# A graph network in one launch: four units' attends between a score and a turn, the last set turned on TensorE, the last layer's first ring loads ahead of the attention's end

### What is the reference?

```python
x = _layernorm(x + _L0_gnn_ref(x, adj, ...))   # agg = adj @ x, message, GRU cell
x = _layernorm(x + _L1_gnn_ref(x, adj, ...))   # normalised adjacency @ (x @ W) + b
# layer 2: attention of every node to its neighbours, H = 4 heads of C = 32
attn = jnp.einsum('nhc,mhc->hnm', q, k) / np.float32(np.sqrt(C))
neg = jnp.where(mask[None], -jnp.inf, attn)            # mask = adj == 0
e = jnp.where(mask[None], 0.0, jnp.exp(neg - m))
alpha = e / denom
out = jnp.einsum('hnm,mhc->hnc', alpha, v)             # then a gate against x @ Ws + bs
# layer 3: hyperbolic layer
mv = mobius_matvec(weight, x, C_IN); h = proj(mobius_add(proj(mv), hyp_bias))
xt = logmap0(h); support_t = adj @ xt                  # then exp, relu, exp maps
```

### Which lines change?

Attends of four units move from behind a turn to between a score and a turn (`ATTEND_LAG` 7 to 8). The unit copies on VectorE fall from 34 to 28 a chunk, those of ScalarE rise by as many, and exponentials are placed anew. The very last set's units 14 and 15 are turned by TensorE and copied like the others, so that the last group's store and loads are gone. The last layer's loads of slots 0 to 3 are issued once the last even set is turned, ahead of the attention's end. In the last layer two turns of an aggregate are a slot later. `OUT_AT` and `X3_AT` move by one unit.

```diff
-ATTEND_LAG = 7
+ATTEND_LAG = 8
-VECTOR_PLACES = (3, 6)
-VECTOR_ALSO = (8, 12, 25, 27, 29, 33, 48, 58, 60, 61, 66, 75, 85, 87, 89, 90, 91, 105, 106, 109, 116, 120, 122, 124)
-VECTOR_NOT = (6, 22, 35, 67, 115, 118)
+VECTOR_PLACES = (6,)
+VECTOR_ALSO = (3, 9, 17, 21, 23, 25, 37, 49, 53, 58, 61, 64, 81, 82, 84, 89, 90, 103, 109, 114, 119, 121, 125)
+VECTOR_NOT = (22, 54, 118)
...
-OUT_AT = 6
+OUT_AT = 7
...
-X3_AT = 57
+X3_AT = 58
...
+GROUP_SETS = CHUNKS * SPC - 1
+LAST_UNITS = [k for k in range(UPC - UPS, UPC) if k % UPS in BLOCK_TURN_AT]
+def is_block_turned(c, k):
+    return k % UPS in BLOCK_TURN_AT and (c * UPC + k) // UPS < GROUP_SETS
...
                 for st in range(SPC):
                     g = c * SPC + st
-                    store_group(g, 0)
+                    if g < GROUP_SETS:
+                        store_group(g, 0)
-                    load_group(g, 0)
+                    if g < GROUP_SETS:
+                        load_group(g, 0)
...
+                if c == CHUNKS - 1:
+                    load_ring(2, 0, True, range(4))
                 load_residuals(c)
...
             load_xt()
-            load_ring(2, 0, True)
+            load_ring(2, 0, True, range(4, SLOTS))
...
                     if k % 2 == 0 and ahead:
                         scores(*ahead, False)
-                    if not is_block_turned(k):
+                    if (k - ATTEND_LAG) % ATTEND_BATCH == 0:
+                        for a in range(k - ATTEND_LAG, k - ATTEND_LAG + ATTEND_BATCH):
+                            if a >= 0:
+                                attend(c, a, first)
+                            elif not first:
+                                attend(c - 1, UPC + a, False)
+                    if not is_block_turned(c, k):
                         turn_unit(c, k, first)
...
-                    if (k - ATTEND_LAG) % ATTEND_BATCH == 0:
-                        for a in range(k - ATTEND_LAG, k - ATTEND_LAG + ATTEND_BATCH):
-                            ...
                 if last_chunk:
-                    for a in range(UPC - 1 - ATTEND_LAG + ATTEND_BATCH, UPC):
+                    for a in range(UPC - ATTEND_LAG, UPC):
                         attend(c, a, first)
...
-            turns = {3: {5: 1}, 4: {2: 2, 5: 3}, 5: {1: 4}, 6: {1: 5}, 7: {1: 6}}
+            turns = {3: {5: 1}, 4: {2: 2, 6: 3}, 5: {2: 4}, 6: {1: 5}, 7: {1: 6}}
...
-                    if k in BY_VECTOR:
+                    if k in BY_VECTOR or (last_chunk and k == LAST_UNITS[0]):
                         copy_unit(c, k, first)
```

More of the change, by code:

```diff
@@ L49 @@
 ATTEND_BATCH = 4
-ATTEND_LAG = 7
+ATTEND_LAG = 8
 BLOCK_TURN_AT = {14: 3, 15: 5}
 GROUPS = ((14, 15),)
-VECTOR_PLACES = (3, 6)
-VECTOR_ALSO = (8, 12, 25, 27, 29, 33, 48, 58, 60, 61, 66, 75, 85, 87, 89, 90, 91, 105, 106, 109, 116, 120, 122, 124)
-VECTOR_NOT = (6, 22, 35, 67, 115, 118)
-EXP_MOVED = {1: 2, 5: 7, 9: 8, 17: 19, 21: 24, 25: 26, 29: 28, 33: 34, 37: 39, 41: 42, 45: 44, 49: 51, 57: 59, 65: 67, 69: 71, 73: 74, 77: 75, 81: 82, 85: 87, 89: 88, 93: 90, 97: 98, 101: 102, 105: 106, 109: 108, 117: 119, 121: 122}
+VECTOR_PLACES = (6,)
+VECTOR_ALSO = (3, 9, 17, 21, 23, 25, 37, 49, 53, 58, 61, 64, 81, 82, 84, 89, 90, 103, 109, 114, 119, 121, 125)
+VECTOR_NOT = (22, 54, 118)
+EXP_MOVED = {1: 3, 5: 7, 13: 12, 21: 22, 29: 28, 37: 39, 45: 44, 49: 51, 53: 54, 57: 58, 61: 60, 69: 70, 73: 74, 77: 76, 81: 83, 85: 84, 89: 87, 93: 90, 101: 103, 105: 106, 109: 108, 113: 114, 121: 122, 125: 124}
 SCORE_LEAD = 13
@@ L105, in __call__ @@
         return c * len(self.names) + self.names.index(name) + 1
-def is_block_turned(k):
-    return k % UPS in BLOCK_TURN_AT
-PE_UNITS = [k for k in range(UPC) if not is_block_turned(k)]
+GROUP_SETS = CHUNKS * SPC - 1
+PE_UNITS = [k for k in range(UPC) if k % UPS not in BLOCK_TURN_AT]
+LAST_UNITS = [k for k in range(UPC - UPS, UPC) if k % UPS in BLOCK_TURN_AT]
+def is_block_turned(c, k):
+    return k % UPS in BLOCK_TURN_AT and (c * UPC + k) // UPS < GROUP_SETS
 def pe_turns(g):
-    return g // UPC * len(PE_UNITS) + sum(k < g % UPC for k in PE_UNITS)
-def block_turns(g):
-    return g // UPS * len(BLOCK_TURN_AT) + sum(u < g % UPS for u in BLOCK_TURN_AT)
+    return g // UPC * len(PE_UNITS) + sum(k < g % UPC for k in PE_UNITS) + sum(
+        (CHUNKS - 1) * UPC + k < g for k in LAST_UNITS)
 def group_of(k):
@@ L143, in __init__ @@
         for k in range(UPC):
-            if not is_block_turned(k):
+            if k in PE_UNITS:
                 self.uses.append(("unit", k))
@@ L173, with unit_bank, last_bank_before @@
 TURN_BANKS = TurnBanks()
+LAST_USE = TURN_BANKS.uses.index(("unit", PE_UNITS[-1]))
 LAST_BLOCK_CHUNK = CHUNKS - BLOCK // CHUNK
+def unit_bank(k):
+    if k in LAST_UNITS:
+        return TURN_BANKS.BANKS[(LAST_USE + 1 + LAST_UNITS.index(k)) % len(TURN_BANKS.BANKS)]
+    return TURN_BANKS.bank(("unit", k))
+def last_bank_before(k):
+    return TURN_BANKS.uses[LAST_USE + 1 + LAST_UNITS.index(k) - len(TURN_BANKS.BANKS)][1]
 BY_VECTOR = [k for k in PE_UNITS if (k % 16 in VECTOR_PLACES or k in VECTOR_ALSO) and k not in VECTOR_NOT]
@@ L364, in _, with load_ring @@
         def _(sp):
-            def load_ring(layer, c, first, slots=SLOTS):
-                for s in range(slots):
+            def load_ring(layer, c, first, slots=range(SLOTS)):
+                for s in slots:
                     turn = layer * CHUNKS + c
@@ L375, in load_ring @@
                         for i, group in enumerate(GROUPS):
-                            sp.wait_ge(blocks_turned[i], sets * len(group))
+                            sp.wait_ge(blocks_turned[i], GROUP_SETS * len(group))
                     if not first:
@@ L459, in load_xt @@
                 for i in range(len(GROUPS)):
-                    sp.wait_ge(group_out[i], 16 * CHUNKS * SPC)
+                    sp.wait_ge(group_out[i], 16 * GROUP_SETS)
                 for i in range(len(SPILLED)):
@@ L684, in turn_bank, with wait_for_copy @@
                     pe.wait_ge(att_act, AA(c - chunks - 1, {"x3": "x3_t", "mx": "mx"}[prev[0]]))
+            def wait_for_copy(c, k):
+                if k in LAST_UNITS:
+                    if k == LAST_UNITS[0]:
+                        pe.wait_ge(unit_copied_dve, CHUNKS * len(BY_VECTOR) + 1)
+                    else:
+                        pe.wait_ge(unit_copied_act, CHUNKS * len(BY_SCALAR) + 1)
+                elif k in BY_VECTOR:
+                    pe.wait_ge(unit_copied_dve, c * len(BY_VECTOR) + BY_VECTOR.index(k) + 1)
+                else:
+                    pe.wait_ge(unit_copied_act, c * len(BY_SCALAR) + BY_SCALAR.index(k) + 1)
             def turn_unit(c, k, first):
@@ L689, in turn_unit @@
                     pe.wait_ge(exp_ready, (c * SPC + st) * H + H)
-                turn_bank(c, first, ("unit", k))
-                b_ = TURN_BANKS.bank(("unit", k))
+                if k in LAST_UNITS:
+                    wait_for_copy(c, last_bank_before(k))
+                else:
+                    turn_bank(c, first, ("unit", k))
+                b_ = unit_bank(k)
                 for h in range(H):
@@ L701, in attend @@
                     pe.wait_ge(rows_act, TA(c * TPC + t - 1, "copied"))
-                if is_block_turned(k):
+                if is_block_turned(c, k):
                     i = group_of(k)
                     pe.wait_ge(group_landed[i], 16 * (P // C) * ((c * UPC + k) // UPS + 1))
-                elif k in BY_VECTOR:
-                    pe.wait_ge(unit_copied_dve, c * len(BY_VECTOR) + BY_VECTOR.index(k) + 1)
                 else:
-                    pe.wait_ge(unit_copied_act, c * len(BY_SCALAR) + BY_SCALAR.index(k) + 1)
+                    wait_for_copy(c, k)
                 for h in range(H):
                     to = bank[h * C:(h + 1) * C, 7, st * P:(st + 1) * P]
-                    if is_block_turned(k):
+                    if is_block_turned(c, k):
                         to = to.rearrange("c (q r) -> c q r", q=P // C)
@@ L939, in copy_unit @@
                         act.wait_ge(gcn_x2_out, 16 * CHUNKS)
-                act.activation(turned[k % TURNED], bank[:, TURN_BANKS.bank(("unit", k)), :],
+                act.activation(turned[k % TURNED], bank[:, unit_bank(k), :],
                                ACT.Copy).then_inc(unit_copied_act, 1)
@@ L998, in attention @@
                         block_weights(c, k // UPT)
-                    if k in BY_SCALAR:
+                    if k in BY_SCALAR or (last_chunk and k == LAST_UNITS[1]):
                         copy_unit(c, k, first)
@@ L1242, in copy_unit @@
                         dve.wait_ge(gcn_x2_out, 16 * CHUNKS)
-                dve.tensor_copy(turned[k % TURNED], bank[:, TURN_BANKS.bank(("unit", k)), :]).then_inc(unit_copied_dve, 1)
+                dve.tensor_copy(turned[k % TURNED], bank[:, unit_bank(k), :]).then_inc(unit_copied_dve, 1)
             def turn_blocks(c, k):
@@ L1342, in attention @@
                     for u, place in BLOCK_TURN_AT.items():
```

(6 more changed lines are left out.)

### What did one profiled run look like?

One profiled execution on the slowest core, in us unless ns is written; L12 is line 12 of the kernel. 1 busy time (PEld: TensorE's weight loads), 2 busy tenths in 40 slices (PEclk: granted clock), 3 DMA queues, 4 the chain that ended last, 5 costly groups with the idle time before them and its releaser, 6 DMA issues. The chain is left out here.

```text
span 1818.2 us, 40352 instructions
## 1 busy us (share of the span) xinstructions
PE 1750.4 (96%) x14992; PEld 1154.3 (63%) x14992; DVE 1256.0 (69%) x2454; ACT 959.6 (53%) x1456; POOL 897.4 (49%) x849
## 2 busy tenths in 40 slices
PE   7999999999997999999999999999999999799996
PEld 3444444444443888888788887888888888444442
DVE  4777775222225899999999999999999999201322
ACT  0110111000103888899899898988988989211101
POOL 0111110111124655778788788787796886341111
PEclk9999999999998999999999999999999999899998
DMA  9866765899997545445454454454454542797891
GB/s 372 319 222 249 266 247 214 288 341 388 378 366 230 177 154 162 147 151 172 135 161 153 155 160 152 152 171 144 158 164 158 164 152 89 299 393 276 286 330 63
DMA packets 139356, 397.96 MB, mean 219 GB/s; under 512 B 16304, under 2 KB 67248, under 8 KB 114608
## 3 DMA queue, kind: packets, MB, share of 16 engines
q1 hardware_dynamic: 118224, 357.88, 56.3%
q10 hardware_dynamic: 18720, 30.42, 4.6%
q0 software_dynamic: 2240, 7.34, 1.3%
HBM read 333.71 MB, written 61.87 MB: 218 GB/s over the span
## 5 line engine op out<-in xcount | busy, mean ns | idle before, releaser
L928 ACT ACTIVATE arena<-arena,small 128x2048 f32<-128x2048 f32 x256 | 512.2, 2001 | 3.2 <-DVE small L1228 3.2
L693 PE MATMUL bank<-ident,arena 128*128 128x128 f32 x3584 | 474.1, 273 | 2.9 <-DVE arena L1272 2.0
L693 PEld LDWEIGHTS bank<-ident,arena 128*128 128x128 f32 x3584 | 418.2, 140 | 69.5 <-DVE arena L1243 3.1
L558 PE MATMUL bank<-arena,stat_s 128*128 128x512 f32 x1008 | 443.1, 596 | 11.6 <-DMA arena<-adj_cols 7.5
L940 ACT ACTIVATE arena<-bank 128x512 f32<-128x512 f32 x624 | 351.3, 596 | 94.7 <-PE bank L693 91.3
L666 PE MATMUL bank<-k,parts 128*128 128x512 f32 x1024 | 372.3, 446 | 12.1 <-DVE small L1228 8.7
L558 PEld LDWEIGHTS bank<-arena,stat_s 128*128 128x128 f32 x1008 | 190.3, 191 | 239.3 <-issue 237.9
L716 PE MATMUL bank<-arena,stat_x 128*32 128x128 f32 x8192 | 276.7, 276 | 3.0 <-DMA arena<-group_dram 3.0
L716 PEld LDWEIGHTS bank<-arena,stat_x 128*32 128x32 f32 x8192 | 208.0, 109 | 58.1 <-issue 50.9
L558 PE MATMUL bank<-arena,stat_x 128*128 128x512 f32 x512 | 228.9, 598 | 11.6 <-DMA arena<-adj_cols 9.3
L1243 DVE COPY arena<-bank 128x512 f32<-128x512 f32 x272 | 181.9, 676 | 30.8 <-PE bank L693 30.6
(11 more groups left out here) (155 smaller groups left out, 1433.4 us busy)
## 6 DMA issues: line engine op xcount, KB each, us to landing
arena<-adj_cols SPq DMA_DIRECT2D x190, 1024.0 KB, 6.2
stat_s<-adj SPq DMA_DIRECT2D x85, 512.0 KB, 4.6
group_dram<-stat_s SPq DMA_DIRECT2D x64, 512.0 KB, 3.1
arena<-group_dram SPq DMA_DIRECT2D x256, 128.0 KB, 2.8
arena<-adj SPq DMA_DIRECT2D x43, 512.0 KB, 4.7
parts<-q_dram SPq DMA_DIRECT2D x128, 64.0 KB, 2.3
k_dram<-arena ACTq DMA_DIRECT2D x28, 256.0 KB, 6.9
q_dram<-arena ACTq DMA_DIRECT2D x28, 256.0 KB, 11.8
```

Of the source, the lines that this page charges most:

```text
L558: mm_ = pe.matmul(bank[:, to, :], stat[:, jt, :], ring[:, s, j, :], start=(jt == 0), stop=(jt == TILES - 1))
L693: last = pe.transpose(bank[:, b_, h * P:(h + 1) * P], cols[:, st % SETS, h, u * P:(u + 1) * P], ident[:, :])
L928: act.activation(cols[:, s_, h, :], cols[:, s_, h, :], ACT.Exp, bias=shift[:, t % 2, 1, i:i + 1], scale=-1.0, accum_out=blocksum[:, t % 2, ...
```

### What were the times without the change?

| | |
|---|---|
| median of 3 runs | 1819.52 us |
| the profiled execution: its time, its span | 1819.84 us, 1818.2 us |
| busy, whole span: PE, DVE, ACT, POOL | 96%, 69%, 53%, 49% |
| busy in 1400 to 1500 us (attention): PE, DVE, ACT | 98.90, 95.41, 91.39 us of 100 |
| attention: waits of PE of which the trace names the releaser, 660 to 1530 us | 5.3, 2.0, 2.0 us |
| VectorE copies of units (L1243), ScalarE copies (L940) | 272 at 676 ns, 624 at 596 ns |
| start of a score to start of the batch of attends behind it | 1517.62 to 1518.26 us |
| TensorE's last turn of the attention ends | 1557.90 us |
| turn of a unit's pair (8 transposes), batch of 4 units' attends | 1.03 us, 1.08 us busy |
| last group: issue of its store and of its loads | 1552.77, 1556.99 us |
| last layer's first ring loads: issue | 1562.80 us |
| granted clock, 1560 to 1570 us, 1570 to 1580, 1580 to 1590 | 0.69, 0.80, 1.00 |
| granted clock, 1700 to 1720 us, 1720 to 1740 | 0.91, 1.00 |
| DMA, 1560 to 1570 us | 90% busy, 313 GB/s |

### What was expected?

The prediction took TensorE to set the pace in all three places: 1819.5 - 11.5 (attention's end) - 4.5 (late turn) - 13 (attention's order) = 1790.5 us, with a range of 1779 to 1805 us.

### Faster or slower?

New time over old: 0.984, so faster.

The kernel with the change takes 1790.46 us (median of 4 runs, 1790.08 to 1791.75) against 1819.63 us (median of 4 runs, one more than in the table ahead), a ratio of 0.984 (95% interval 0.982 to 0.986): 29 us less, the time that was forecast. The profiled executions span 1788.6 and 1818.2 us, 29.6 us apart.

A forecast was written before the change was run, and what follows sets the result against it.

The forecast's parts named there:

- The attention's end: End of the attention into the last layer: 3.0 + 7.5 + 2.0 - 1.0 = 11.5 us saved.
- the last group's trip to DRAM and back: Attention's end: TensorE's 3.00 us wait for the last group goes, for one pair of turns of about 1.0 us.
- the early loads: Last layer's ring slots 0 to 3 load from about 1547 us, before TensorE needs them near 1561; 7.5 us wait goes.
- The clock behind the wait: Last layer's first slot after the wait: 8 records in 5.46 us at a lower granted clock, against 3.47; 2.0 us saved.
- The late turn in the last layer: Turn waiting 3.42 us for an aggregate, plus about 1.5 us of clock dip; next turn becomes as tight, so 4.5 us saved.
- The attention: New order saves 0.08 us a batch, about 20 us over 256 batches; waits for copies take part back, 13 us counted.
- The strongest other side: Attention: fuller ScalarE makes TensorE wait 0.3 us a batch, 77 us against 29 gained, 1867 us; chance of slower 0.03.

### Why the prediction held in its sum, and where its steps did not

**The cause of the measured outcome.** The kernel fell from 1819.6 to 1790.5 us because TensorE, which sets the pace (busy 96% of the span before), needed less time in three places. Between the two traces it spent 13.6 us less in the attention, 11.2 us less at the attention's end (9.5 us of waits, 1.8 us of slower records), and 4.7 us less in the last layer, at a late turn. The largest single cause that was undone alone is the turn of the very last two units on TensorE, which took their trip to DRAM and back off the path: without it the kernel took 7.8 us more. The forecast for the three places was 13, 11.5 and 4.5 us, together 1790.5 us. The sum holds; two of its three terms were reached on a wrong or incomplete reason.

**The attention's end: right size, wrong owner.** The prediction gave 3.0 us to the last group's trip to DRAM and back, and 7.5 us to loading the first four ring slots early. With only the early loads undone the kernel took 1790.1 us, that is, they brought nothing once the trip was gone. With only the last group's trip put back it took 1798.3 us, 7.8 us more: TensorE waited 3.62 us for the group, 1.70 us for the ring and 1.78 us for spilled loads. In the DMA-issuing queue the group's store and loads stood ahead of everything of the next layer, and the queue waited for their semaphores: before, the group's loads went out at 1556.99 us and the ring's at 1562.80 us. Turning the last two units on TensorE, for 1.03 us, freed the queue; then the ring's loads were in time from either place. The time foretold for the early loads was right (they went out at 1532.84 us, 14 us before TensorE needed them); the step that failed is to take them as the reason for the 7.5 us. With the trip kept the early place did help, as the wait for the ring was 1.70 us and not 7.49 us. It is worth some 3.4 us there, an estimate from the 11.2 us between the traces less the 7.8 us of the trip alone; no kernel had both undone.

**The clock behind the wait: right.** Before, TensorE idled 7.49 us, and the granted clock was 0.69 and 0.80 of full speed in the two stretches of 10 us from 1560 us, so that part of each was at the lower of the two levels (1.2 and 2.4 GHz); the first eight records took 5.46 us. After, without an idle, it was 1.00, the upper level, and they took 3.70 us. The forecast had 2.0 us for this; it was 1.8 us. The Trainium skill says in "TensorE: Matmul & The Clock Gate", section "What's actually happening", that the default is a throttled clock which activity releases, 1.2 GHz against 2.4 GHz; the trace agrees, 8 records costing 5.46 us after the idle and 3.70 us without it.

**The late turn in the last layer: right.** The forecast was 4.5 us: 3.4 of wait and 1.5 of slower records, less a little because the next turn becomes just as tight. It was 4.7 us between the two traces, and with the two turns put back a slot earlier alone the kernel took 1796.3 us, 5.8 us more by the medians and 5.4 by the spans (3.52 us of wait, 2.4 us of slower records). The next turn did become as tight: ScalarE's copy of its aggregate ends at 1698.84 us and the turn starts at 1698.89 us. The 32 records ahead of each of the two turns take 13.99 us from their start to the turn, where 40 records earlier take 17.17 us (1652.81 to 1669.98 us), which would be 13.74 us for 32. So about 0.25 us is lost at each, an estimate, and 3.52 + 2.4 - 0.5 gives the 5.4 us.

**The attention: size right by luck, reason half right.** The prediction took 0.18 us off each batch, for turns followed by a score instead of by attends, gave back 0.10 us for a score followed by attends, and so had 0.08 us a batch, 20 us in all; it then took off 7 us for waits for ScalarE's copies. Both were mis-sized. Measured is 3.88 to 3.84 us, 0.04 us a batch, which would be 10 us if all 256 batches were alike. The missed price is that a pair of turns behind attends takes 0.85 us up to the next score, not the 0.79 us of a pair behind a score. And TensorE's waits for ScalarE's copies came to 1.7 us. In the Trainium skill, "Perfetto Trace Analysis", section "Tensor Engine Instruction (MATMUL, LD_WEIGHTS)", TensorE's end times are called an estimate; in this trace a pair of turns shows 1.04 us busy although the next score starts 0.79 us after it, so distances between starts are what can be summed, and only over a whole period. With only the order of the attends and the placement of copies and exponentials undone, a chunk took 120.82 instead of 119.92 us, and the kernel 1794.7 us, 4.2 us more by the medians and 5.4 by the spans.

What filled the gap is a part of the change that the prediction put at nothing: the turn of a row block's output and that of x3 (the layer's normed result) come one unit later. Before, TensorE waited for VectorE 0.76 us ahead of x3's turn in each of seven chunks, and 0.49 us ahead of a unit's turn in four chunks, because VectorE was still reading a row block's output out of the PSUM bank that this turn writes. The list of waits has both (5.3 and 2.0 us from 600 to 1560 us). With the old order, the later places alone took a chunk from 122.15 to 120.82 us. With the new order and fewer copies on VectorE they are worth only 0.64 us a chunk (1795.1 us for the kernel with them undone alone, 4.7 us more by the medians and 3.0 by the spans), for then no wait ahead of x3's turn is left at the old place either, only 0.3 us a chunk for the bank. So the 13.6 us are order with placement and the two places. Counted over the attention alone, undoing the first costs 6.5 us and undoing the second 4.2 us, and 2.9 us are what either alone would have brought. The new placement under the old order was not run, so the shares of order and placement, and which part of the placement serves x3's turn, stay open.

**The strongest other side: it did not come true, and a danger that it did not name was there.** The prediction feared 1867 us from a fuller ScalarE, with 0.3 us of wait in each of 256 batches. From 800 to 1500 us ScalarE's busy share did rise, from 89 to 92 of each 100 us to 92 to 94, but TensorE's waits for its copies were 1.7 us in all. The danger lay in keeping the old placement: with the new order of the attends on the old places of copies and exponentials the kernel took 1847.2 us, and there TensorE waited for VectorE's masks, 42.7 us in 60 waits, against 3.7 us for ScalarE's copies. The placement that comes with the order prevents it.

### What carries over to other kernels?

When a wait names a DMA, follow the queue that issued it back to what stood ahead, before moving the load itself: here 1 us more of TensorE's work took a round trip out of an in-order queue and gave 7.8 us, and with that done the earlier load gave none. A list of waits of a stretch is to be read against the diff line by line; two turns that the diff moves by one unit, and whose old places went with waits of 0.5 and 0.8 us, were worth 0.6 to 1.3 us of a chunk's 2.2. The line that waits is also to be looked up in the kernel: the wait of 0.5 us stands at a unit's turn, and its reason was the bank. An order and the placement of the other engines' work are one change: the new order on the old placement was 57 us slower than on its own.

### What did the runs show of the hardware that was not expected?

- An engine can be late without being full. With the old placement under the new order VectorE was busy 90 to 93 of 100 us, less than the 95 to 96 of the kernel before, and TensorE lost 42.7 us to it. In the case looked at, a copy that waited 0.96 us for its turned unit held the mask behind it, and the score behind that mask waited 1.02 us; the longest such wait of a copy was 4.3 us.
- The distance from a pair of transposes to the next score depends on what came before the pair: 0.79 us behind a score, 0.85 us behind attends.
- A wait of 3.52 us, at the late turn of the last layer when put back, costs more than itself: the next 32 records took 16.29 instead of 13.90 us, at a mean granted clock of 0.83 in the 20 us from 1680 us.
